# Reordering the first loads and the first transpositions ahead of a long run of matrix products

**Profile.** How to read it: one execution, slowest core, us unless ns; L and a number is a source line. 1 busy time by engine, 2 the same in 40 slices (tenths; PEclk the granted TensorE clock), 3 DMA queues, 4 the chain that set the end, 5 groups by cost and what they waited for, 6 DMA issues and landing times.

```text
span 864.1 us, 17884 instructions
## 1 busy us (share of the span) xinstructions
PE 850.9 (98%) x4990; PEld 756.0 (87%) x4990; DVE 619.4 (72%) x1309; ACT 467.6 (54%) x1292; POOL 651.9 (75%) x602
## 2 busy tenths in 40 slices
PE   6999999999999999999999999999999999999998
PEld 5888888888989899998989898989898989989986
DVE  4797887767586867676857676675858676767783
ACT  4433443447555656465647474646556564647772
POOL 4787888869787868686877787878778686877690
PEclk9999999999999999999999999999999999999999
DMA  8679888766664746464646565655647474643502
GB/s 233 156 183 218 232 210 214 205 170 125 143 116 123 138 104 127 108 134 97 137 102 132 108 132 105 134 104 121 121 110 129 114 127 107 131 102 86 152 13 86
DMA packets 450157, 116.40 MB, mean 135 GB/s; under 512 B 419920, under 2 KB 424016, under 8 KB 450128
## 3 DMA queue, kind: packets, MB, share of 16 engines
q1 hardware_dynamic: 450128, 116.05, 60.0%
HBM read 78.78 MB, written 37.22 MB: 134 GB/s over the span
## 4 chain that ended last, share of the span: by engine, by line
PE 95%; POOL 1%; DVE 1%; SPq 1%; DMA 1%; issue 1%; ACT 0%; POOLq 0%; DVEq 0%
PE bank L1117 64%; PE bank L1219 17%; PE bank L1145 7%; PE bank L1146 7%; PE bank L1108 1%; DMA ctx_area<-in_ctx 1%; SPq L455 0%; POOL woT L649 0%; POOL pT L661 0%; SPq L473 0%; POOL scores_area L644 0%; ACT scores_area L865 0%; POOL wvT L649 0%; DVE found_max L1408 0%; DVE qT L1380 0%
## 5 line engine op out<-in xcount | busy, mean ns | idle before, releaser
L1117 PE MATMUL bank<-wvT,ctxT 128*128 128x256 f32 x1536 | 186.9, 283 | 0.0
L1117 PEld LDWEIGHTS bank<-wvT,ctxT 128*128 128x128 f32 x1536 | 185.5, 192 | 0.0
L1117 PE MATMUL bank<-xT,wqT 128*128 128x512 f32 x768 | 180.1, 390 | 0.3 <-POOL wqT L649 0.2
L1117 PEld LDWEIGHTS bank<-xT,wqT 128*128 128x128 f32 x768 | 143.1, 188 | 29.8 <-DVE attn_sum L1428 0.4
L1117 PE MATMUL bank<-woT,attnT 128*128 128x512 f32 x720 | 166.5, 390 | 0.0
L1117 PEld LDWEIGHTS bank<-woT,attnT 128*128 128x128 f32 x720 | 134.1, 188 | 27.1
L865 ACT ACTIVATE scores_area<-scores_area,neg_max 128x128 f32<-128x128 f32 x256 | 99.8, 391 | 47.0 <-DVE neg_max L1411 42.8
L1438 DVE STREAM_TRANSPOSE rows<-scores_area 128x512 f32<-128x512 f32 x62 | 41.9, 694 | 83.9 <-POOL scores_area L644 82.6
L702 POOL TENSOR_TENSOR kT<-kept_area,kT 128x512 fp32r<-128x512 f32 x64 | 81.7, 1300 | 23.0 <-ACT kT L913 23.0
L635 POOL TENSOR_TENSOR scores_area<-mask_add,pos 128x1024 f32<-128x1024 bf16 x32 | 69.7, 2177 | 23.8 <-DVE scores_area L1402 23.8
L655 POOL TENSOR_TENSOR attnT<-attn_sum,attnT 128x256 fp32r<-128x256 f32 x120 | 85.3, 747 | 0.0
(11 more groups left out here) (119 smaller groups left out, 1671.1 us busy)
## 6 DMA issues: line engine op xcount, KB each, us to landing
keys<-staged SPq DMA_DIRECT2D x64, 256.0 KB, 2.8
kept_area<-keys SPq DMA_DIRECT2D x32, 512.0 KB, 4.1
blocked_probs<-rows SPq DMA_DIRECT2D x62, 256.0 KB, 2.0
pT_f<-blocked_probs SPq DMA_DIRECT2D x248, 64.0 KB, 2.7
raw<-in_L_xattn_w_k SPq DMA_DIRECT2D x64, 128.0 KB, 3.4
raw<-in_L_xattn_w_q SPq DMA_DIRECT2D x64, 128.0 KB, 3.3
raw<-in_L_xattn_w_v SPq DMA_DIRECT2D x64, 128.0 KB, 3.1
raw<-in_L_xattn_w_out SPq DMA_DIRECT2D x128, 64.0 KB, 2.5
```

The lines of the kernel that those rows point to most:

```text
L1117: last = nc.tensor.matmul(bank, stationary[s], moving[t], start=(m == 0), stop=(m == n - 1))
```

**Starting point.**

| | before |
|---|---|
| median of three runs | 864.76 us |
| the profiled execution: its own time, its span | 866.15 us, 864.1 us |
| TensorE matmuls (PE) busy | 850.9 us, 98% of the span |
| VectorE, ScalarE, GpSimd busy | 72%, 54%, 75% |
| the chain of waits that ended last | PE 95%, every other entry 1% or less |

**Reference program.**

```python
def _L0_xattn_ref(hidden_states, key_value_states, attention_mask, position_bias, ln_weight, w_q, w_k, w_v, w_out):
    B, LQ, LK, D, H, DH = (2, 128, 128, 512, 32, 128)
    x = _rmsnorm(hidden_states, ln_weight)
    h_q = (x @ w_q.T).reshape(b, lq, H, DH)
    h_k = (key_value_states @ w_k.T).reshape(b, lk, H, DH)
    h_v = (key_value_states @ w_v.T).reshape(b, lk, H, DH)
    score = jnp.einsum('bqhd,bkhd->bhqk', h_q, h_k)
    score = score + position_bias[None]
    m = attention_mask[:, None]
    score = jnp.where(m, score, -jnp.inf)
    score = jax.nn.softmax(score, axis=-1)
    score = jnp.where(m, score, 0.0)
    attn = jnp.einsum('bhqk,bkhd->bqhd', score, h_v).reshape(b, lq, H * DH)
    return hidden_states + attn @ w_out.T
...
x = x + jnp.tanh(g_xattn[0]) * _L0_xattn_ref(_layernorm(x, axis=-1), ctx_4096, mask_BxSxS2_bk0, ...)
x = x + jnp.tanh(g_ffn[0]) * _L0_ffn_ref(_layernorm(x, axis=-1), L0_ffn_weight, L0_ffn_weight_scale, L0_ffn_bias)
```

**Patch.** The first pair's key weights go to the head of SyncE's queue. Context tiles 0 to 3 (the near ones) are issued by ScalarE, ahead of everything else that it does, and tiles 4 to 7 stay on SyncE's queue behind the weights. TensorE turns five tiles instead of six ahead of C11 and three instead of two behind it. The T rows of batch 2 are made by GpSimd instead of VectorE. All of T's turns now stand ahead of the last plain block C22; before, the last two stood behind it. The lists of ScalarE and VectorE follow: the first four splits of context tiles stand ahead of the first key weights, and the copies of C21, C12 and C22 out of their banks change places with splits.

```diff
@@ SyncE
-            load_ctx(0)
-            load_ctx(1)
             load_k(0)
-            for b in range(2, B):
+            for b in range(HB, B):
                 load_ctx(b)
             sp.wait_ge(kw_turned, 2)
             load_k(1)
@@ GpSimd
             key_weights_lo("A1", 0)
             key_weights_lo("S21", 0)
-            t_rows_of(0)
-            t_rows_of(1)
+            for b in (0, 1, 2):
+                t_rows_of(b)
@@ ScalarE
+            for b in range(HB):
+                act.dma_start(ctx_tile[b], ctx_rows[b]).then_inc(ctx_landed[b], 16)
             act.wait_ge(eps_ready, 1)
             act.wait_ge(ident_ready, 1)
             nc.scalar.activation(sqrt_dummy[:, :], ident[:, 0:1], ACT.Sqrt)
...
-            turn_hi(("CT", 0))
-            turn_hi(("CT", 1))
+            for b in range(HB):
+                turn_hi(("CT", b))
             key_weights_hi("A1", 0)
-            turn_hi(("CT", 2))
-            turn_hi(("CT", 3))
             key_weights_hi("S21", 0)
             for b in range(HB, B):
                 turn_hi(("CT", b))
             copy_plain("C11")
+            copy_plain("C21")
             for pair in range(2):
                 turn_hi(("TT", TT_ORDER[0], pair))
-            copy_plain("C21")
-            for b in TT_ORDER[1:3]:
+            copy_plain("C12")
+            for b in TT_ORDER[1:]:
                 for pair in range(2):
                     turn_hi(("TT", b, pair))
-            copy_plain("C12")
             for u in range(UNITS):
...
-                if u == 0:
-                    for pair in range(2):
-                        turn_hi(("TT", TT_ORDER[3], pair))
-                    copy_plain("C22")
                 if u + 1 < UNITS:
                     key_weights_hi("S21", u + 1)
+                if u == 0:
+                    copy_plain("C22")
@@ TensorE
-            for b in range(6):
+            for b in range(HB + 1):
                 turn(("CT", b))
             multiply_plain("C11")
-            turn(("CT", 6))
-            turn(("CT", 7))
+            for b in range(HB + 1, B):
+                turn(("CT", b))
             multiply_plain("C21")
             for pair in range(2):
                 turn(("TT", TT_ORDER[0], pair))
             multiply_plain("C12")
-            for b in TT_ORDER[1:3]:
+            for b in TT_ORDER[1:]:
                 for pair in range(2):
                     turn(("TT", b, pair))
             multiply_plain("C22")
-            for pair in range(2):
-                turn(("TT", TT_ORDER[3], pair))
@@ VectorE
-            turn_lo(("CT", 0))
-            turn_lo(("CT", 1))
+            for b in range(HB):
+                turn_lo(("CT", b))
             turn_key_weights(0)
-            for b in range(2, B):
+            for b in range(HB, B):
                 turn_lo(("CT", b))
             t_rows_of(3)
             for pair in range(2):
                 turn_lo(("TT", TT_ORDER[0], pair))
             turn_key_weights(1)
-            t_rows_of(2)
             for b in TT_ORDER[1:]:
```

**Outcome.** About level: a run takes 0.25% more time than it did.

| | before | after |
|---|---|---|
| median | 865.88 us (19 runs) | 868.29 us (19 runs, 866.85 to 869.22) |
| ratio | 1 | 1.0025, 95% interval 1.0019 to 1.0031 |
| profiled execution: its own time, its span | 866.15 us, 864.1 us | 867.15 us, 865.1 us |

The kernel became 2.4 us slower; the forecast was 863.5 us, 1.2 us faster than the 864.76 us of the three runs before that it started from. Nineteen runs before give 865.88 us, so of the 4.8 us between forecast and median 1.1 lie in the base; the rest is the gain of 1.2 us that did not come and the loss of 2.4.

The account below looks back on a forecast made before the run. TensorE, 98% busy, was taken to bound the kernel, so only the head could give time. The sum 2.6 - 1.2 - 0.6 + 0.4 = 1.2 us gained gave 863.5 us, range 861.7 to 865.6.

Parts of the forecast that it names:

- The weights some 0.9 us sooner, the first block at 10.3 us, 2.6 us gained: Head: weights first in the queue come some 0.9 us sooner; C11 starts at about 10.3 us, some 2.6 us earlier.
- The first block is slow after idle time: C11 on TensorE: after idling, its early matmuls are slow; perhaps 4.6 us instead of 3.37, 1.2 us lost.
- Six of T's turns (of the differences of context rows) in a row wait for their banks: T's turns ahead of C22: six in a row wait for banks ScalarE and VectorE still split, about 0.6 us lost.
- TensorE's gap of 0.40 us behind the first 12 matmuls of the products goes, and the batch of differences on GpSimd is in time: Products: last turns' splits hide behind C22, so the 0.40 us gap goes; GpSimd's third batch should still be in time.
- What the head gains or loses passes on through the products to the end: Whole kernel: bringing the first block forward moves all that follows; the 1.2 us gained, 0.14% of the time, reaches the end.
- The rival that the prediction named: C11 and C21: idle time leaves TensorE at its slow early rate through both, 4.9 us lost, giving 867.3 us.

**Why the prediction was wrong.**

The main cause: the first key weights reached their users later, not sooner, although they stood first in their queue. VectorE turned them at 9.68 us in the profiled run, and at 11.08, 11.24 and 11.38 in three variants with the same loads and the same list on VectorE; before, it did so at 8.41. The first block of products waits for this. Two things did it. First, ScalarE's queue sent four near tiles (1 MB) through the same DMA engines at the same time, so the weights took longer to land: they were complete at 8.4 us in the profiled run, no sooner than before, and at about 9.4 to 9.6 in the three variants. Second, the new lists of VectorE and ScalarE kept them behind the split of the last of these tiles: VectorE reached them 1.3 us after they were complete in the profiled run and 1.7 us after in the variants.

The medians bear out both. With the turns of T and the third batch of differences changed alone the ratio was 0.9995, with the loads and the head's order changed alone 1.0037, so the loss is in the head. Putting the work of the head back into its old order, with the new loads kept, took the ratio from 1.0025 to 1.0010 (0.9998 to 1.0021), though the intervals overlap slightly; turning the weights ahead of the fourth tile's split, as the only edit to the change, took it to 1.0005 (0.9993 to 1.0016); and with the old order and only two tiles issued by ScalarE beside the weights, which then were turned at 7.34 us, it was 0.9987 (0.9977 to 0.9997). How much of the 2.4 us each of the two costs is not settled.

Point by point, with the sizes of the profiled run:

- "The weights some 0.9 us sooner, the first block at 10.3 us, 2.6 us gained" (13.03 less 10.3 is 2.7): this step failed. It took over the landing time of before (3.7 us a load) while adding a megabyte beside it, and did not follow VectorE's list, where four splits instead of two now stood ahead of the weights. The loads landed in 4.1 to 5.9 us in the profiled run, and in up to 6.5 us in a variant. The block began at 12.45 us instead of 13.03: 0.58 us gained, not 2.6.
- The first block is slow after idle time: right in its size. It was put at 4.6 us and took 4.40, against 3.37 before, 1.03 lost. With 12 transposes that do no work put ahead of it, so that TensorE stayed busy, it took 3.85 us; this fits idle time as the reason, and one execution does not settle it.
- Left out of the sum: one tile's transposes moved from ahead of the first block to behind it, 1.31 us there instead of 0.87, 0.44 lost.
- Six of T's turns (of the differences of context rows) in a row wait for their banks: right. From the end of the third plain block (C12) to the products it took 5.94 us instead of 5.36, 0.58 lost; 0.6 was said.
- TensorE's gap of 0.40 us behind the first 12 matmuls of the products goes, and the batch of differences on GpSimd is in time: right. With the turns of T and this batch changed alone the ratio was 0.9995 (0.9986 to 1.0004).
- What the head gains or loses passes on through the products to the end: true only roughly. In the profiled pair the end of the products came 0.93 us later, TensorE's next long run 1.91 us later and the end of the span 1.0 us later, and in the variant with two tiles beside the weights TensorE lost 1.40 us in two waits amid the products. Before the change, too, the chain of waits lies on other engines for most of the stretch from 178 to 211 us, so TensorE is not the bound there.

The sum of the measured terms is -0.58 + 1.03 + 0.44 + 0.58 - 0.40 = +1.07 us, close to the 1.0 us between the spans of the profiled pair; that the two agree is in part chance, as the stages behind the products first add to the delay and then make it up. The medians are 2.4 us apart. The rest fits the 1.4 to 1.7 us by which the weights were turned later in the three variants than in this one execution: there the first matmuls of the products with a T row began 2.32 to 3.18 us later than before, against 1.00 in the profiled run. One profile per kernel can't show how often each landing time occurs, nor what the later stages add each time, so this last part is argued, not shown.

The rival that the prediction named, a TensorE slow through two whole blocks, was not the way: the second block took 2.76 us, as before (2.75). The slower first block added about 1 us, on top of the late weights.

The Trainium skill, "DMA: Bandwidth & Descriptors", section "Issuing engines are not separate DMA queues", says that DMAs started by different engines run on the same 16 DMA engines and interleave, and that a second issuing engine saves only the time of issuing. On the sharing the traces agree: from 4 to 6 us the busy share was 1.00 before with one queue and 1.01 with two in the variant with the old lists, and there the weights' loads stretched from 3.7 to as much as 6.5 us.

**What to carry to other kernels.**

Before a load is moved to another engine's queue, read the DMA busy share of that stretch: where it is near 1, as here (1.00), what is sent beside an awaited load can delay it by as much as the earlier issue gains, so send beside it only as much as is used sooner. An engine that works through a list in order turns a late tile into a late everything-behind-it, so a load that was moved forward gains only if its user stands in the list at the place where it lands. A single execution also varies by more than such an effect: the profiled one of the variant with two tiles on the second queue lay 2.8 us above its own median (869.27 against 866.43 us), and its excess did not lie in the head but in waits of the products and behind them. So a trace is read for its mechanism, and the size is taken from the medians.

**What the runs showed of the hardware.**

- The weights move at less than half the rate of the tiles while the DMA engines are as busy: 157 GB/s at a share of 1.00 from 4 to 6 us before, where the weights move (in packets of 128 bytes in the trace), and 369 GB/s at 0.98 from 8 to 10, where tiles move (packets of 2048 bytes). Whether the packet size is the reason, no run shows.
- Issuing can be held up too. The four issues of the weights on SyncE took 3.77 us before, 3.79 in the profiled run of the change and 4.58 to 5.33 us in five variants with four tiles beside them, one of them 2.49 us, and what stands behind them in that queue is issued only afterwards.
- TensorE's granted clock reads 1.00, the upper of its two levels (2.4 GHz), in every stretch read, the one of 13.9 to 19.1 us in the run with the loads and the head's order alone among them, yet there the first block's 12 matmuls took 5.29 us after 2.26 us of idle time (0.44 us each) and a later block of the same form 2.76 us (0.23 each). The row of the clock does not show this slow start; the durations do. The Trainium skill, "TensorE: Matmul & The Clock Gate", Part 1, says of the clock that "the default state is throttled, and activity releases the throttle"; the durations agree with that, the recorded clock does not.
